# Fixed regions of rows per expert in a first mixture, and shared batches ahead of the routed experts in a second

### What does this kernel compute?

```python
# first mixture (E = 8, K = 2, hidden 512)
gates = softmax(xf @ gate_w); topw, topi = top_k(gates, 2); topw /= sum(topw)
h = gelu(ln(xf @ w1[e] + b1[e]))            # for each expert e
y = h @ w2[e] + b2[e]
out = ln(sum over the two chosen experts of topw * y + xf)
# second mixture (E = 32, K = 4, capacity 320, hidden 256)
dest = e * cap + pos                        # the position in the expert's queue
h = silu(xe @ w1[e]) * (xe @ w3[e])         # xe: rows gathered for expert e
y[token] += weight * (h @ w2[e])
z = silu(xf @ sw1) * (xf @ sw3) @ sw2       # the shared expert, all tokens
return y + z
```

### What was edited?

`slots_in0` grows from 5,120 rows to one region of 2,048 rows for each expert, so that a slot is the expert times 2,048 plus the position. `Routing` of the first layer now makes the slots and scatters each batch in the attention, with the token and the second choice beside the row. `place_first` keeps only a chain that finds, for each of the 40 tiles, its expert, its first row and how many of its rows are used; SyncE reads the first row into a register ahead of each load. The zeros of `slots_in0` are written batch by batch in the first attention, those of `slots_in1` in `experts_first`, in 40 pieces between the loads. The tables w2, b1 and b2 are loaded at the end of the first attention, into the room of its stacks. In `experts_second` four batches of the shared expert come ahead of the routed ones and four behind, and rows of the slots are asked for behind the weights of three experts.

```diff
@@ attention
+    if fill:
+        tables_over_stacks(p, c)
+        p.top = start
...
-                if exists(b, -2) and l == 1:
+                if exists(b, -2):
                     R.scatter(pool, b - 2, u)
...
-                pool.wait_ge(R.xn_kept, B + 2)
+                R.scatter(pool, B - 1, (B - 1) % 2)
+                pool.wait_ge(R.xn_copied, B)
                 pool.wait_ge(R.x_shifted, B)
...
             if fill:
-                sp.wait_ge(c["filled"], B * c["FILLS"] * 16)
+                load_tables(sp, p, c, shifted)
+                sp.wait_ge(c["filled"], B * 16)
@@ Routing
+        if part == 2 and self.l == 0:
+            ready()
+            then(nc.vector.scalar_tensor_tensor(self.slotf[:], self.idxf[:], float(N), self.pos[:], ALU.mult, ALU.add))
...
     def scatter(self, pool, r, u):
-        table = self.c["slots_in1"]
+        table = self.c[f"slots_in{self.l}"]
+        if self.l == 0:
+            pool.wait_ge(self.cleared[u], use_of(r, u) * 16 + 16)
         pool.wait_ge(self.slots_done, r + 1)
...
+def load_tables(sp, p, c, shifted):
+
+    PARTS = 4
+    sp.wait_ge(shifted, (B - 1) * H)
+    for n in range(PARTS):
+        at = slice(n * E0 // PARTS, (n + 1) * E0 // PARTS)
+        sp.dma_start(c["w2"][:, at].rearrange("p e k d -> p (e k) d"),
+                     p.dram["m0_w2"][at].rearrange("e (k p) d -> p (e k) d", p=P)).then_inc(c["tables_loaded"], 16)
+    sp.wait_ge(shifted, B * H)
+    for n, w in (("b1", H0), ("b2", D)):
+        sp.dma_start(c["m0_" + n][:].rearrange("p e w -> p (e w)"), across_partitions(p.dram["m0_" + n], E0 * w))\
+            .then_inc(c["tables_loaded"], 16)
+    sp.wait_ge(c["tables_loaded"], (PARTS + 2) * 16)
@@ place_first
-            for k in range(K):
-                for t in range(NT):
-                    nc.gpsimd.indirect_dma_start(table, bass.IndirectOffsetOnAxis(ap=SLOT[:, k, t:t + 1], axis=0),
-                                                 c["xn"][:, t, :], None, bounds_check=table.shape[0] - 1,
-                                                 oob_is_err=False).then_inc(scattered, 16)
-            pool.wait_ge(scattered, 16 * K * NT)
...
+            together(nc.vector.scalar_tensor_tensor(ROW[:], count[:], float(P), tile_offset[:], ALU.mult, ALU.add),
+                     nc.vector.tensor_tensor(UNUSED[:], c["tile_row"][:], tile_limit[:], ALU.is_ge))
+            together(nc.vector.tensor_scalar(UNUSED[:], UNUSED[:], float(EMPTY), -1.0, ALU.mult, ALU.add))
@@ experts_first
-                sp.dma_start(xg[u][:], c["slots_in0"][bass.ds(j * P, P), :]).then_inc(x_loaded[u], 16)
-
-            in_steps(sp, TILES0, [(0, load)], NB)
+                row = sp.value_load(ROW[0:1, bass.ds(j, 1)], min_val=0, max_val=E0 * N - P)
+                sp.dma_start(xg[u][:], c["slots_in0"][bass.ds(row, P), :]).then_inc(x_loaded[u], 16)
+
+            def clear(j, u):
+
+                sp.dma_start(cleared[bass.ds(j, 1)].rearrange("o p x -> p (o x)"), c["zero_row"][:]).then_inc(slots_cleared, 16)
+
+            in_steps(sp, TILES0, [(0, load), (0, clear)], NB)
+            sp.wait_ge(slots_cleared, 16 * TILES0)
@@ experts_second
-            in_steps(sp, E1, [(1, load_rows), (0, load_weights)], NB)
+            in_steps(sp, E1, [(0, load_weights), (2, load_rows)], NB)
...
+            def shared(first, n):
+                for s in range(n + 2):
+                    if s < n:
+                        F.up(pe, first + s, s % 2, lambda part: F.shared_parts[part][:, 0:2], S)
+                    if s >= 2:
+                        F.down(pe, first + s - 2, s % 2, lambda part: F.shared_parts[part][:, 2], [(0, P), (P, P)])
+
+            pe.wait_ge(F.shared_low, 1)
+            shared(0, FIRST)
             in_steps(pe, E1, [(0, turn), (1, up), (2, down)], NB)
-            pe.wait_ge(F.shared_low, 1)
-            in_steps(pe, B, [(0, lambda b, u: F.up(pe, E1 + b, u, lambda part: F.shared_parts[part][:, 0:2], S)),
-                             (2, lambda b, u: F.down(pe, E1 + b, u, lambda part: F.shared_parts[part][:, 2], [(0, P), (P, P)]))])
+            shared(E1 + FIRST, B - FIRST)
@@ prepare_mixtures
-        for l in (0, 1):
-            rows = c[f"slots_in{l}"].rearrange("(b p n) d -> b p n d", b=B, p=P)
-            sp.dma_start(rows[bass.ds(b, 1)].rearrange("o p n d -> p (o n) d"),
-                         c["zero_row"][:, 0:rows.shape[3]].unsqueeze(1).broadcast_to([P, rows.shape[2], rows.shape[3]]))\
-                .then_inc(c["filled"], 16)
+        if not isinstance(b, int) or b >= 2:
+            sp.wait_ge(R.cleared[u], use_of(b, u) * 16)
+        sp.dma_start(rows[bass.ds(b, 1)].rearrange("o p e x -> p (o e) x"),
+                     c["zero_row"][:].unsqueeze(1).broadcast_to([P, E0, 2 * (D + EXT)])).then_inc(R.cleared[u], 16)
```

More of the change, by code:

```diff
@@ L153, in load_constants @@
     c["minus_half"] = p.sb("minus_half", [P, NT], fp32)
-    c["zero_row"] = p.sb("zero_row", [P, D + EXT], fp32)
+    c["zero_row"] = p.sb("zero_row", [P, 2 * (D + EXT)], fp32)
     c["stats"] = p.sb("x_stats", [P, NT, 6], fp32)
@@ L535, in attention @@
     start = p.top
-    KS = [p.sb(f"k_stack{l}{u}", [P, H, S], fp32r) for u in (0, 1)]
-    QS = [p.sb(f"q_stack{l}{u}", [P, H, S], fp32r) for u in (0, 1)]
+    KS, QS = zip(*[[p.sb(f"{n}_stack{l}{u}", [P, H, S], fp32r) for n in "kq"] for u in (0, 1)])
     V = [p.sb(f"v{l}{u}", [P, TB, H, HV], fp32) for u in (0, 1)]
@@ L699, in batch @@
                 if fill:
-                    fill(sp, b)
+                    fill(sp, b, u, R)
                 if F:
@@ L1098, in routing_constants @@
     c["count"] = p.sb("count", [P, TILES0], fp32)
+    c["tile_row_i"] = p.sb("tile_row_i", [P, TILES0], int32)
+    c["tile_row"] = p.sb("tile_row", [P, TILES0], fp32)
     c["token_i"] = p.sb("token_i", [P, NT + SPARES * NS], int32)
@@ L1153, in __init__ @@
         if l == 0:
-            self.HOT, self.POS = c["hot"], c["pos"]
             self.shift = p.sb("m0_ln_bb", [P, D], fp32)
@@ L1166, in __init__ @@
         self.hold_pool = p.sb(f"m_hold_pool{l}", [1, 2], fp32)
-        self.xn = [p.sb(f"m_xn{l}{u}", [P, TB, D + (EXT if l == 1 else 0)], fp32) for u in (0, 1)]
+        self.xn = [p.sb(f"m_xn{l}{u}", [P, TB, D + EXT], fp32) for u in (0, 1)]
         self.xnt = p.sb(f"m_xnt{l}", [P, KT, S], fp32)
@@ L1189, in __init__ @@
             self.wt = p.sb("choice_share", [P, K, TB], fp32)
-            self.pos = p.sb("choice_position", [P, K, TB], fp32)
             self.over_cap = p.sb("choice_over", [P, K, TB], fp32)
-            self.slotf = p.sb("slot_f", [P, K, TB], fp32)
-            self.slot = [p.sb(f"slot{u}", [P, K, TB], int32) for u in (0, 1)]
-            self.scattered = p.pool_dma_sem("scattered1")
+        else:
+            self.cleared = [p.sem(f"slots_cleared{u}") for u in (0, 1)]
+            self.xn_copied = p.sem("xn_copied")
+        self.pos = p.sb(f"choice_position{l}", [P, K, TB], fp32)
+        self.slotf = p.sb(f"slot_f{l}", [P, K, TB], fp32)
+        self.slot = [p.sb(f"slot{l}{u}", [P, K, TB], int32) for u in (0, 1)]
+        self.scattered = p.pool_dma_sem(f"scattered{l}")
         self.gate_loaded = p.sem(f"m{l}_gate_loaded")
@@ L1212, in __init__ @@
         self.slots_done = p.sem(f"m{l}_slots_done")
-        self.STEPS = 13 if l == 0 else 26
+        self.STEPS = 15 if l == 0 else 26
     def begin_dve(self, dve):
@@ L1218, in begin_dve @@
         dve.sem_inc(self.step, self.STEPS)
-        if self.l == 1:
-            for xn in self.xn:
-                self.nc.vector.memset(xn[:, :, D:], 0.0)
+        for xn in self.xn:
+            self.nc.vector.memset(xn[:, :, D:], 0.0)
         self.nc.vector.memset(self.carry[:], 0.0).then_inc(self.places_read, 1)
@@ L1463, in place @@
             ready()
-            if self.l == 0:
-                nc.vector.tensor_reduce(self.POS[:, :, at], self.picked[:], AX.X, ALU.add)
-                for k in range(K):
[L1467 to L1470, removed]
+            then(nc.vector.tensor_reduce(self.pos[:], self.picked[:], AX.X, ALU.add))
+        if part == 2 and self.l == 0:
+            ready()
+            then(nc.vector.scalar_tensor_tensor(self.slotf[:], self.idxf[:], float(N), self.pos[:], ALU.mult, ALU.add))
         if part == 2 and self.l == 1:
@@ L1478, in place @@
         if part == 3:
-            if self.l == 1:
-                ext = self.xn[u][:, :, D:D + 1 + 2 * K]
-                nc.vector.tensor_copy(ext[:, :, 0:1], self.c["token"][:, at].unsqueeze(2))
+            ext = self.xn[u][:, :, D:D + 1 + 2 * K]
+            nc.vector.tensor_copy(ext[:, :, 0:1], self.c["token"][:, at].unsqueeze(2))
+            if self.l == 0:
+                nc.vector.tensor_copy(ext[:, :, 1:2], self.idxf[:, 1].unsqueeze(2))
+            else:
                 nc.vector.tensor_scalar(ext[:, :, 1:1 + K], self.idxf[:].rearrange("p k t -> p t k"), 1.0, None, ALU.add)
                 nc.vector.tensor_copy(ext[:, :, 1 + K:1 + 2 * K], self.wt[:].rearrange("p k t -> p t k"))
```

(145 more changed lines are left out.)

39 lines of the change are left out of this document (19 added, 20 removed).

### What does the profiler show before the change?

The page is one execution under the profiler, slowest core; times in us unless marked ns, Lnnn a source line. Parts: engine busy times, 40 slices in busy tenths (PEclk is TensorE's granted clock), DMA queues, the critical chain, the costliest instruction groups (busy, mean ns, idle before and its releaser), DMA issues. The chain is left out here.

```text
span 1248.5 us, 23265 instructions
## 1 busy us (share of the span) xinstructions
PE 950.3 (76%) x6065; PEld 754.0 (60%) x6066; DVE 733.0 (59%) x2293; ACT 498.5 (40%) x1040; POOL 437.5 (35%) x528
## 2 busy tenths in 40 slices
PE   2948799998402999994872998888507999999883
PEld 2836577776301566663661776676406888888783
DVE  3556366664501667774965668887524666666555
ACT  1312344445101344441340555445204666666531
POOL 1030012111173244343223103344441666666643
PEclk9967899999656999997995899999756999999998
DMA  6987777883081111113776976673126676666155
GB/s 197 302 197 172 163 162 171 177 207 115 23 312 67 44 57 61 61 58 96 257 252 102 168 167 143 148 159 139 45 81 191 201 218 191 204 215 192 63 180 168
DMA packets 132464, 191.20 MB, mean 153 GB/s; under 512 B 15212, under 2 KB 110136, under 8 KB 129328
## 3 DMA queue, kind: packets, MB, share of 16 engines
q1 hardware_dynamic: 120080, 160.29, 48.5%
q0 software_dynamic: 10624, 27.80, 6.2%
q10 hardware_dynamic: 1696, 2.36, 0.6%
HBM read 109.98 MB, written 81.46 MB: 153 GB/s over the span
## 5 line engine op out<-in xcount | busy, mean ns | idle before, releaser
L1044 ACT ACTIVATE probs<-ps_p 128x512 f32<-128x512 f32 x256 | 150.6, 598 | 185.0 <-PE ps_p L760 180.5
L896 DVE TENSOR_REDUCE neg_max<-ps_s 128x2 f32<-128x512 f32 x256 | 171.3, 686 | 85.6 <-PE ps_s L732 83.8
L732 PE MATMUL ps_s<-k_stack,q_stack 65*128 65x256 f32 (+1 forms) x512 | 136.6, 366 | 27.2 <-DMA q_stack<-qd 21.1
L760 PE MATMUL ps_p<-q_stack,k_stack 128*128 128x256 f32 x512 | 126.5, 332 | 0.0
L732 PEld LDWEIGHTS ps_s<-k_stack,q_stack 65*128 65x128 f32 (+1 forms) x512 | 98.3, 214 | 38.6 <-issue 21.3
L2187 POOL DMA_INDIRECT expert_parts<-ye,sum_row x96 | 105.5, 1099 | 25.1 <-issue 25.1
L760 PEld LDWEIGHTS ps_p<-q_stack,k_stack 128*128 128x128 f32 x512 | 99.7, 195 | 10.9
L1262 POOL TENSOR_TENSOR m_rstd<-m_var,minus_half 128x2 f32<-128x2 f32 x16 | 11.4, 713 | 269.0 <-DVE m_var L1256 269.0
L1718 ACT ACTIVATE ht<-ps_m0ht,m_ln 128x128 f32<-128x128 f32 x160 | 60.1, 456 | 83.8 <-PE ps_m0ht L1689 83.8
L1681 PE MATMUL ps_m0h<-m_w,xgt 128*128 x160 | 81.3, 632 | 2.4 <-issue 1.0
L1697 PE MATMUL ps_m0y<-m_w,ht 128*128 x320 | 75.9, 380 | 0.6 <-DVE ys L1756 0.4
(11 more groups left out here) (276 smaller groups left out, 2492.4 us busy)
## 6 DMA issues: line engine op xcount, KB each, us to landing
m_w<-in_m_w SPq DMA_DIRECT2D x96, 256.0 KB, 3.7
k_stack<-kd SPq DMA_DIRECT2D x96, 128.0 KB, 4.2
q_stack<-qd SPq DMA_DIRECT2D x96, 128.0 KB, 5.7
slots_in<-zero_row SPq DMA_DIRECT2D x8, 1360.0 KB, 9.0
xe<-slots_in SPq DMA_DIRECT2D x32, 272.0 KB, 2.7
kd<-k_parts SPq DMA_DIRECT2D x32, 256.0 KB, 2.6
vd<-v_ones SPq DMA_DIRECT2D x16, 512.0 KB, 3.8
qd<-q_parts SPq DMA_DIRECT2D x32, 256.0 KB, 2.7
```

The source lines that it names most:

```text
L732: last = nc.tensor.matmul(bank[:, qt], QS[u][0:rows, n, qt * P:(qt + 1) * P], KS[u][0:rows, n], start=not masked, stop=not masked or qt == ...
L760: last = nc.tensor.matmul(bank[:, kt], KS[u][:, h, kt * P:(kt + 1) * P], QS[u][:, h], start=in_rows and not masked, stop=not masked and in ...
L896: nc.vector.tensor_reduce(NMAX[u][:, :, n], ps_s[n % 2][:], AX.X, ALU.max, negate=True).then_inc(reduced, 1)
L1044: nc.scalar.activation(PT[:, h % NP], ps_p[h % 2][:], ACT.Exp).then_inc(probs_done, 1)
```

### How fast was the old version?

| what | value |
|---|---|
| median of 3 runs | 1240.12 us (1239.88 to 1245.35) |
| the profiled execution | 1250.2 us, span 1248.5 us |
| PE busy | 950.3 us (76%) |
| DVE busy | 733.0 us (59%) |
| ACT busy | 498.5 us (40%) |
| POOL busy | 437.5 us (35%) |
| DMA moved | 191.20 MB, mean 153 GB/s |
| scatter of the first mixture | from 345.2 us, 32 issues |
| window 360 to 400 us | PE busy 6.57 of 40 us, POOL 19.93 |
| window 920 to 930 us | PE busy 0.00 of 10 us, POOL 6.43 |

### Did it help?

The edit cost 0.52% of the run time.

Median after 1250.35 us (1243.99 to 1258.22, 20 runs), before 1244.82 us (1236.19 to 1253.46, 20 runs): ratio 1.0052, 95% interval 1.0031 to 1.0073. A gain of 32 us was forecast, from 1240.1 to 1208 us; 5.5 us were lost.

What follows compares the result with a forecast made beforehand. TensorE was taken to idle between first attention and first mixture, waiting for GpSimd's scatters, and again before the second mixture's routed products. Sum: 1240.1 - 34 + 2 + 6 - 6 = 1208 us, between 1197 and 1219; faster 0.93.

Steps and rivals of the forecast that it cites:

- The wait for the scatter: Between first attention and first mixture: six of eight batches scatter under the attention, first tile load near 357, 34 us earlier.
- The shared batches ahead: Second mixture: routed experts start about 12 us later, win back about 6, last addition some 6 us earlier; about cancel.
- Two us allowed for the attention: In the attention: 2 us added for more VectorE steps and DMA traffic.
- The rival: First attention: GpSimd's scatter waits, about 7.5 us a batch, hold up additions, 60 us against 34, so 1266 us; slower 0.03.
- The base: Whole kernel before the change: 1240.1 us, from which the sum to 1208 us starts.

Runs made afterwards that it cites:

- the last run: 231 one-element memsets added at the end of VectorE's first attention, on the changed kernel with old load order and early register read: 1216.61 us, ratio 0.9772.

### Why was the prediction wrong?

- **The wait for the scatter: right.** The prediction took the stretch from the first attention to the first tile to shrink by 34 us. It went from 65.3 to 34.4 us, 30.9 less. The gain is real, and was given back later.
- **The main cause: three costs outside the stretch that was removed, none of them in the sum, took back more than it saved.** Taken out one after the other, they bring the kernel from 1250.35 us to 1236.69 (order of the loads), 1227.32 (register read) and 1216.61 (place of VectorE's code): 33.7 us together. The sum was 1240.1 - 34 + 2 + 6 - 6: 2 us for the first attention, nothing in all for the second mixture, and no term for the tiles of the first. By the traces the second attention became 8.7 us longer, the second mixture 12.5 us and the tiles 10.8 us. With all three gone it is at 0.9772 (0.9753 to 0.9790) of the kernel before, 27.6 us faster than that kernel's median beside it, near the 32 us forecast.
- **Rows behind the weights of three experts: left out of the sum.** The prediction priced the four shared batches put ahead of the routed experts and said that the two sides of the second mixture "about cancel", without asking what the new queue order ties together. The change asks for an expert's rows behind the weights of three experts, in place of one. In one queue, a row load behind weights waits for what the weights wait for: a split of weights on VectorE. The rows landed late, TensorE waited for them 19 times, 17.1 us in all. With the old order alone the kernel took 1236.69 us, 13.7 less, and those waits were gone. This is the largest of the three.
- **The shared batches ahead: right that they cancel.** The prediction had the routed experts start 12 us later, win back 6 and gain 6 at the end. Against all eight behind, with the order put back in both, four ahead made the first routed rows 6.7 us later, shortened the routed stage by 2.3 us and the end by 6.6 us; 1236.69 and 1236.66 us were measured.
- **The register read ahead of each tile's load: left out of the sum.** The load was just in time before: released by VectorE, issued 0.34 us later, landed 2.1 us after that. The read behind the release made it 1.03 us, and the tiles became 10.8 us longer, not all of it by the read: with the read ahead of the waits they were 4.2 us shorter and the kernel took 1245.05 us, 5.3 less; beside the old order of the loads it brought 9.4 us. The 40 stores of zeros between the loads, the obvious suspect, were not the cause: moved away they left the tiles at 178.5 us against 178.8.
- **Two us allowed for the attention: too few, and for the wrong one.** In the second attention, whose computation the change leaves alone, VectorE stood still for 6.8 us where the loop over its batches jumps back, and the stage went from 223.8 to 232.5 us. With 231 instructions of no use put ahead, so that the later code of VectorE moved on, the wait was gone, the stage took 223.1 us, and the kernel was 10.7 us faster than without them. Packets that load code stand beside the wait in all six traces that have it, and in neither of the two that don't; that these instructions also brought a tile, which moves other tiles' addresses, was not tested apart.
- **The rival, that GpSimd's wait for its scatters holds up every batch of the first attention (60 us): rightly held to be unlikely.** GpSimd did wait for them there, 35.9 us in five of its additions to x, 7.2 us each where 7.5 was assumed, but VectorE's later addition to x never waited for GpSimd, and the stage took 242.7 us against 247.8, no longer within its spread of some 7 us.
- **The base.** The prediction started from 1240.1 us, the median of three runs; over 20 runs it is 1244.8. That is 4.7 of the 42 us between forecast and result.
- What stays open: 4 to 7 us of the first mixture's tiles. That the early read brought more beside the old order (9.4 us) than alone (5.3) is within what these few runs can't tell apart.

### What carries over to other kernels?

When a change reorders the entries of a DMA queue, write down for each entry what the entries ahead of it wait for: in a queue that waits in order, a load inherits all of that. A load that lands just in time has no room for a register read between its release and its issue; read the register first. And when a stage that was not touched gets longer by a wait for nothing that the profile shows, look for packets that load code beside it, and move that engine's code by some instructions of no use: here that one run removed it.

### What was not expected of the hardware?

The 231 memsets, in the timeline of VectorE in the last run:

```profile
337.04 1.84 DVE L1018 MEMSET padding<- 1x1 f32 x79
339.20 3.64 DVE L1018 MEMSET padding<- 1x1 f32 x128 [0.32 <-issue]
343.16 0.70 DVE L1018 MEMSET padding<- 1x1 f32 x24 [0.32 <-issue]
```

Between them VectorE paused for 0.32 us, twice, 128 instructions apart; and the wait of 6.8 us in the second attention stood beside three packets on the queue that loads code. That queue's packets carry 8.1 KB each (42 with 0.34 MB in the changed kernel). The Trainium skill, "Runtime: NRT & Kernel Launch", section "Instruction fetch mechanics", says that an engine's code is fetched in blocks of 16 KiB, 256 instructions, while the block before is executed, and that the cost of crossing a boundary is mostly hidden. Here the pauses lie 128 instructions apart, not 256, and 0.32 us of each was not hidden. The 6.8 us were not hidden either, but stood at a jump back, not in code run straight on. The runs show that they go when VectorE's code is moved, not which step of the fetch took the time.
